# Attention and ternary feed-forward on eight cores: residual by column groups, sums ahead of attention, two kept weight blocks, an earlier scale, K by half tiles

**Profiler page.** How to read it: one execution, slowest core, us unless ns; L and a number is a source line. 1 busy time by engine, 2 the same in 40 slices (tenths; PEclk the granted TensorE clock), 3 DMA queues, 4 the chain that set the end, 5 groups by cost and what they waited for, 6 DMA issues and landing times.

```text
span 1237.7 us, 19301 instructions; the slowest of 8 cores (1224.9 to 1237.7 us)
## 1 busy us (share of the span) xinstructions
PE 1172.6 (95%) x6400; PEld 574.6 (46%) x6400; DVE 845.8 (68%) x1234; ACT 799.3 (65%) x838; POOL 147.1 (12%) x294
## 2 busy tenths in 40 slices
PE   4899999999997999999999999999999989988995
PEld 2344456666665444444444444444444434443442
DVE  2332366777767567667886887777887865968486
ACT  0352477777788655447777778766537758579945
POOL 0010122222222000001010010000001112111200
PEclk9999999999998999999999999999999999999998
DMA  9999999999989899968999999997547768697757
GB/s 298 342 338 298 315 294 283 280 276 277 271 244 323 270 342 343 330 229 275 321 311 346 345 326 301 329 310 259 177 168 225 221 173 248 190 301 224 217 187 263
DMA packets 61449, 342.54 MB, mean 277 GB/s; under 512 B 6880, under 2 KB 7136, under 8 KB 29088
## 3 DMA queue, kind: packets, MB, share of 16 engines
q1 hardware_dynamic: 38592, 225.87, 54.9%
q0 software_dynamic: 22752, 115.35, 31.6%
HBM read 328.61 MB, written 20.97 MB: 282 GB/s over the span
## 4 chain that ended last, share of the span: by engine, by line
PE 79%; DMA 10%; DVE 4%; ACT 3%; issue 3%; POOL 0%; ACTq 0%; DVEq 0%; POOLq 0%; SPq 0%
PE ps L1063 27%; PE ps L1173 14%; PE ps L1026 12%; PE ps L914 8%; PE ps L942 5%; PE ps L964 5%; PE ps L870 4%; DMA W2F<-w_sb 3%; PE ps L866 3%; DMA ST<-xT 2%; DMA WAB<-w_sb 2%; DMA RB<-x1spill 1%; DMA ST<-w_sb 1%; ACT W2I L1348 1%; PE ps L1011 1%
## 5 line engine op out<-in xcount | busy, mean ns | idle before, releaser
L1212 ACT ACTIVATE PT<-ps 128x768 bf16<-128x768 f32 (+3 forms) x176 | 148.7, 867 | 67.7 <-PE ps L942 65.4
L1063 PE MATMUL ps<-XT,OPW 128*128 128x512 bf16 x768 | 176.4, 379 | 1.9 <-ACT TG L1414 1.9
L1063 PE MATMUL ps<-XS,OPW 128*128 128x512 bf16 x768 | 171.0, 379 | 0.0
L1026 PE MATMUL ps<-XT,QNE 128*128 128x512 bf16 x704 | 154.3, 382 | 5.6 <-DVE QNE L1551 2.9
L914 PE MATMUL ps<-X,WQ 128*128 128x512 bf16 x512 | 130.2, 379 | 1.9 <-DVE QT L1532 1.3
L1196 ACT ACTIVATE ST<-ST 128x1024 f32<-128x1024 f32 (+1 forms) x67 | 95.4, 1425 | 43.6 <-DMA ST<-w_sb 43.6
L1063 PEld LDWEIGHTS ps<-XT,OPW 128*128 128x128 bf16 x768 | 75.1, 98 | 92.7 <-issue 2.3
L1063 PEld LDWEIGHTS ps<-XS,OPW 128*128 128x128 bf16 x768 | 75.2, 98 | 90.6
L1316 ACT ACTIVATE STI<-ST,SM 128x2048 int32<-128x2048 f32 x54 | 107.3, 1992 | 11.5 <-DMA ST<-w_sb 11.4
L1348 ACT ACTIVATE W2I<-W2F,SM 128x1024 int32<-128x1024 f32 (+3 forms) x87 | 97.7, 1127 | 21.0 <-DMA W2F<-w_sb 21.0
L1026 PEld LDWEIGHTS ps<-XT,QNE 128*128 128x128 bf16 x704 | 69.0, 98 | 89.4 <-issue 8.1
(11 more groups left out here) (159 smaller groups left out, 1691.6 us busy)
## 6 DMA issues: line engine op xcount, KB each, us to landing
ST<-w_sb SPq DMA_DIRECT2D x167, 1024.0 KB, 11.3
WAB<-w_sb POOLq DMA_DIRECT2D x43, 1024.0 KB, 12.3
W2F<-w_sb POOLq DMA_DIRECT2D x73, 512.0 KB, 5.7
ST<-xT SPq DMA_DIRECT2D x16, 1024.0 KB, 13.5
XR<-xq POOLq DMA_DIRECT2D x8, 1024.0 KB, 21.3
WQ<-wq_sb POOLq DMA_DIRECT2D x16, 512.0 KB, 11.9
x1spill<-XR POOLq DMA_DIRECT2D x8, 1024.0 KB, 9.8
X<-x1spill SPq DMA_DIRECT2D x24, 256.0 KB, 6.2
```

The costliest lines, as they stand in the source:

```text
L1026: mm = e.matmul(bank(b), qn(k)[:, ec * 128:(ec + 1) * 128], XT[:, ec * 1024 + hf * 512:ec * 1024 + (hf + 1) * 512], start=(ec == 0), stop= ...
L1063: mm = e.matmul(bank(q_bank(q, i)), OPA[q % 2][a][:, k_ * 128:(k_ + 1) * 128], x(k_), start=(first and k_ == 0), stop=(k_ == 7), skip_grou ...
L1212: e.activation(dst, src, AF.Exp).then_inc(ex.up(), 1)
```

**Timings so far.**

| | us |
|---|---|
| median of 3 runs | 1242.53 (1236.49 to 1332.04) |
| the profiled execution, time | 1239.39 |
| its span on the slowest core (the cores: 1224.9 to 1237.7) | 1237.7 |
| PE busy (matmul) | 1172.6 (95%) |
| DVE busy | 845.8 (68%) |
| ACT busy | 799.3 (65%) |
| POOL busy | 147.1 (12%) |
| moved by DMA | 342.54 MB, mean 277 GB/s |

**Reference program.**

```python
x = _layernorm(x + attn(x, Wq, bq, Wk, bk, Wv, bv))   # x: (4, 2048, 2048)
def ternary_quant(w):
    s = jnp.mean(jnp.abs(w))                           # one scale for the whole matrix
    return jnp.clip(jnp.round(w / s), -1.0, 1.0) * s
w1q, w3q, w2q = ternary_quant(w1), ternary_quant(w3), ternary_quant(w2)   # w1, w3: (5461, 2048)
g = jax.nn.silu(einsum('bsd,hd->bsh', x, w1q)) * einsum('bsd,hd->bsh', x, w3q)
x = _layernorm(x + einsum('bsh,dh->bsd', g, w2q))
```

**Patch.** Tiles x11, x15 and the first of WV are loaded, cast and multiplied in halves, and the first WV tile is cast on DVE; the loads of constants and of the V bias are put later. XR is loaded in four column groups of 512, the first before attention and the others at heads 0 to 11. Fourteen w1 and w3 tiles are summed ahead of attention, six of them on DVE between the evacuations of the second K and V pass; the sums in attention are spread anew. The sums go through w1's blocks 2 to 42 first and then 0 and 1, and these two stay in their slots until they are quantised. w1's scale is made at head 10. The matmul of w3's scale goes ahead of the last early w1 unit.

```diff
-    PRE = 8
-    EARLY = [3, 2, 6]
-    LATE = [3, 1, 1, 1, 2, 1, 1, 1, 2, 1, 1, 1, 2, 1, 1, 5]
+    KEPT = (NHC - 2, NHC - 1)
+    AB_TILE = ([("w1", i) for i in range(2, NHC)] + [("w1", i) for i in range(2)]
+               + [("w3", i) for i in range(KEEP, NHC)] + [("w3", i) for i in range(KEEP)])
+    PRE = 14
+    PRE_DVE = (1, 3, 5, 7, 9, 11)
+    SCALE_AT = 10
+    QUANT_AT = ((SCALE_AT, 2), (SCALE_AT, 6), (12, 2))
+    W1_2 = 50
+    LATE = [3, 2, 1, 1, 1, 2, 1, 2, 1, 1, 1, 1, 1, 1, 0, 5]
...
     def act_steps(h):
-        return (1, 6) if h < 12 else (1, 4, 6, 8) if h < 15 else (2, 4)
+        return (6, 8) if h == 0 else (1, 6) if h < 12 else (1, 4, 6, 8) if h < 15 else (2,)
     def dve_steps(h):
-        return (2, 2, 3, 6, 7) if h < 12 else (2, 6, 7) if h < 15 else (4, 5)
+        return (6, 7) if h == 0 else (2, 2, 6, 7) if h < 6 else (2, 2, 6, 7) if h == SCALE_AT else (2, 2, 3, 6, 7) if h < 15 else (4, 5)
...
-    CAST_DVE = [t for e in range(4) for t in (("wk", e), ("x", 8 + e), ("x", 12 + e))]
-    CAST_ACT = [("wv", e) for e in range(4)] + [("x", i) for i in range(8)]
+    CAST_DVE = [t for e in range(4) for t in (("wk", e), ("x", 8 + e), ("x", 12 + e))] + [("wv", 0)]
+    CAST_ACT = [("wv", e) for e in range(1, 4)] + [("x", i) for i in range(8)]
+    HALVES = (("x", 11), ("x", 15), ("wv", 0))
+    SPQ = CAST_DVE + CAST_ACT + [("a", j) for j in range(W1_2)]
+    SPQ += [("w", 2)] + [("a", j) for j in range(W1_2, plans[False].n_att - 1)]
...
-            if n == 3:
+            if n == 6:
                 e.dma_start(out=CFT[:], in_=d_cf).then_inc(cf.up(16), 16)
+            elif n == len(CAST_DVE):
+                e.dma_start(out=BV[:], in_=d_bv).then_inc(bvs.up(16), 16)
+            elif n == len(CAST_DVE) + len(CAST_ACT):
                 e.dma_start(out=CB[:], in_=d_cb).then_inc(cb.up(16), 16)
-                e.dma_start(out=BV[:], in_=d_bv).then_inc(bvs.up(16), 16)
...
-            e.dma_start(out=ST[s][:], in_=src).then_inc(st_s[s].up(16), 16)
+            if (kind, i) in HALVES:
+                e.dma_start(out=ST[s][:, 0:1024], in_=src[:, 0:1024]).then_inc(hv[HALVES.index((kind, i))].up(16), 16)
+                e.dma_start(out=ST[s][:, 1024:2048], in_=src[:, 1024:2048]).then_inc(st_s[s].up(16), 16)
+            else:
+                e.dma_start(out=ST[s][:], in_=src).then_inc(st_s[s].up(16), 16)
...
-        def load_xr(s):
+        def load_xr(s, g=0):
             w.wait_ge(kv, 16 if s < 4 else 24 if s < 6 else 32)
-            e.dma_start(out=XR[s][:], in_=d_xq[s]).then_inc(xr_s[s].up(16), 16)
+            w.wait_ge(xr_s[s], 16 * g)
+            e.dma_start(out=XR[s][:, 512 * g:512 * g + 512],
+                        in_=d_xq[s][:, 512 * g:512 * g + 512]).then_inc(xr_s[s].up(16), 16)
...
+                if u == 3 and h < 12:
+                    load_xr(2 * (h % 4), h // 4 + 1)
+                    load_xr(2 * (h % 4) + 1, h // 4 + 1)
...
+        for half in range(2):
+            w.wait_ge(cd, cd_no(("wv", 0), half))
+            for i in range(4):
+                w.wait_ge(kd, i + 1)
+                for ec in range(2 * half, 2 * half + 2):
+                    v_mm(2, i, i, ec)
...
-                if h == 11 and u == 0:
-                    w.wait_ge(qd, 24)
+                if h == SCALE_AT and u == 0:
+                    w.wait_ge(qd, 2 * SCALE_AT + 2)
                     scale_mm(0, 7)
...
         for k in range(3, NF):
             for hf in range(2):
+                if (k, hf) == (NF - 1, 1):
+                    b = (2 * NF + 5) % 8
+                    kind, hc, h2 = UNIT_OF[2 * NF - 8]
+                    w.wait_ge(si, sil_no(hc, h2) + 1)
+                    scale_mm(1, b)
                 unit("w1", k, hf)
-        b = (2 * NF + 5) % 8
-        kind, hc, hf = UNIT_OF[2 * NF - 8]
-        w.wait_ge(si, sil_no(hc, hf) + 1)
-        scale_mm(1, b)
...
+        cast("x", 11, 0)
+        cast("x", 11, 1)
+        cast("x", 15, 0)
+        cast("x", 15, 1)
+        k_evac(0, 0)
+        k_evac(0, 1)
+        cast("wv", 0, 0)
+        k_evac(0, 2)
+        cast("wv", 0, 1)
         for ci in (0, 1):
+            for i in range(0 if ci else 3, 8):
+                k_evac(ci, i)
+                if ci and i in (3, 5, 7):
+                    abs_part(PRE_DVE[(i - 3) // 2], 0)
             for i in range(8):
+                if ci and i in (2, 4, 6):
+                    abs_part(PRE_DVE[2 + i // 2], 0)
```

More of the change, by code:

```diff
@@ L251, in _build_nc @@
     xr_s, st_s = sems("xr", 8), sems("st", 5)
-    cd, ca, wq_s = sems("cd"), sems("ca"), sems("wq", 3)
+    cd, ca, wq_s, hv = sems("cd"), sems("ca"), sems("wq", 3), sems("hv", 3)
     spl_s, w2f_s, x1r_s, wab_s = sems("spl", 8), sems("w2f", 8), sems("x1r", 4), sems("wab", 5)
@@ L273, in _build_nc @@
               gp, gdv, gact, pm, cp, rn, r2, r1, sg, ni, xsum, t2, t1, sop, po, w2r, rz, bs, rb_s, xx, w2c_s] + wab_s + x1r_s + wt + gs + spl2_s + [xar_s]
-             + [cd, ca] + wq_s + xr_s + st_s + spl_s + w2f_s)
+             + [cd, ca] + wq_s + hv + xr_s + st_s + spl_s + w2f_s)
     CHUNKS = (2, 3, 0, 1)
@@ L285, in _build_nc @@
     KEEP = 5
-    AB_TILE = ([("w1", i) for i in range(NHC)] + [("w3", i) for i in range(KEEP, NHC)]
-               + [("w3", i) for i in range(KEEP)])
+    KEPT = (NHC - 2, NHC - 1)
+    AB_TILE = ([("w1", i) for i in range(2, NHC)] + [("w1", i) for i in range(2)]
+               + [("w3", i) for i in range(KEEP, NHC)] + [("w3", i) for i in range(KEEP)])
     ND = 3
@@ L331, in __init__ @@
             self.act, self.dve, self.at = {}, {}, {}
-            self.head = [self.take("act", 1) for _ in range(PRE)]
+            self.head = [self.take("dve" if j in PRE_DVE else "act", 1) for j in range(PRE)]
             self.rest = []
             if n_att:
-                self.max = [self.take("act", 1) for _ in range(n_att - PRE)]
+                self.max = [self.take("dve" if j in KEPT else "act", 1) for j in range(PRE, n_att)]
             else:
@@ L342, in __init__ @@
             for k in range(4, NF):
-                n = LATE[k - 3] if k < NF - 1 else NAB - self.next
+                n = LATE[k - 3] - (k == 4) if k < NF - 1 else NAB - self.next
                 self.late[k] = [self.take("act" if self.next < NAB - KEEP else "dve", 1) for _ in range(n)]
@@ L359, in heads @@
                     if u in act_steps(h):
-                        if not act:
+                        if not act and self.next not in KEPT:
                             j = self.take("act", 2)
@@ L363, in heads @@
                             self.at[j] = h
-                        self.act[(h, u)] = act.pop(0)
-                    if h >= 12 and u == 2 and h < HH - 1:
-                        dve += [("q", h - 12, 0), ("q", h - 12, 1)]
+                        if act:
+                            self.act[(h, u)] = act.pop(0)
+                    for k in range(3):
+                        if (h, u) == QUANT_AT[k]:
+                            dve += [("q", k, 0), ("q", k, 1)]
                     for _ in range(dve_steps(h).count(u)):
@@ L373, in heads @@
             self.rest = dve
+            assert not act and all(self.at[j] < SCALE_AT for j in range(PRE, NHC))
     plans = {False: Plan(0)}
     plans[True] = Plan(plans[False].n_att)
-    CAST_DVE = [t for e in range(4) for t in (("wk", e), ("x", 8 + e), ("x", 12 + e))]
-    CAST_ACT = [("wv", e) for e in range(4)] + [("x", i) for i in range(8)]
-    SPQ = CAST_DVE + CAST_ACT + [("a", j) for j in range(PRE + 42)]
-    for k, n in enumerate(EARLY + LATE):
+    CAST_DVE = [t for e in range(4) for t in (("wk", e), ("x", 8 + e), ("x", 12 + e))] + [("wv", 0)]
[3 more added lines that the diff above has]
+    SPQ += [("w", 2)] + [("a", j) for j in range(W1_2, plans[False].n_att - 1)]
+    for k, n in enumerate(LATE, 3):
         SPQ += [("w", k)] + [("a", len([1 for q in SPQ if q[0] == "a"]) + i) for i in range(n)]
@@ L384, in _build_nc @@
     SPQ += [("p", m) for m in range(len(WP))]
-    SLOT = [(n + 1) % 5 if n < NE else (n - NE) % 3 for n in range(len(SPQ))]
+    SLOT = [(n - NE) % 5 if n < NE else (n - NE) % 3 for n in range(len(SPQ))]
     LOAD = {}
@@ L390, in _build_nc, with cd_no @@
         LOAD[("w", NF + i)] = LOAD[("a", NAB - KEEP + i)]
+    for i in range(2):
+        LOAD[("w", i)] = LOAD[("a", KEPT[i])]
+    def cd_no(tile, half=1):
+        n = CAST_DVE.index(tile)
+        return n + 1 + sum(t in HALVES for t in CAST_DVE[:n]) + (half if tile in HALVES else 0)
     def o_bank(h, s):
@@ L698, in sp_pass @@
                 if SPQ[before[-1]] in CAST_DVE:
-                    w.wait_ge(cd, CAST_DVE.index((was, j)) + 1)
+                    w.wait_ge(cd, cd_no((was, j)))
                 elif SPQ[before[-1]] in CAST_ACT:
@@ L709, in sp_pass @@
                     w.wait_ge(qn_s, qn_no(NF + j - (NAB - KEEP)))
+                elif was == "a" and j in KEPT:
+                    w.wait_ge(qn_s, qn_no(KEPT.index(j)))
                 elif was == "a":
@@ L873, in pe_pass @@
```

(71 more changed lines are left out.)

**Outcome.** Run time went up by 1.3%.

The changed kernel is slower: median 1255.81 us (lowest 1251.94) against 1240.96 us, ratio 1.0132 with a 95% interval of 1.0102 to 1.0161, by the ratio some 16 us. Forecast were 1235 us and a range of 1227 to 1244. (The ratios in this document leave out executions that cores at a lower granted clock had made longer, and the medians hold them; the highest here were 1458.58 and 1332.04 us.)

The account below looks back on a forecast made before the run. The prediction took TensorE to bound the kernel where the change acts, with only its idle time to win. Gains of 4 and 2.5 us and 0 to 1 us, less 1 us, made about 5.5 us: 1235 us, range 1227 to 1244.

Parts of the forecast that it names:

- Residual loads, sums ahead of attention and kept w1 blocks: Around and in attention: moved DMA, ACT or DVE work that TensorE does not wait for, 0 to 1 us won.
- The start: K and V stage: loads and casts by halves start the last K matmuls some 2.5 us earlier; 4 us won that last.
- The scale's move: Early w1 stage: w3's scale matmul one unit earlier mostly removes the 2.9 us QNE wait; 2.5 us with the first scale's.
- the first scale's wait: TensorE's 0.5 us wait for SM at the first scale, expected mostly to go, within the 2.5 us counted for scales.
- The price of denser heads: Attention heads 6 to 9: the residual's half tile adds some 10% more bytes at DMA share 0.96; 1 us lost.
- The strongest way to the other side: In and ahead of attention: late loads hold ScalarE, VectorE, then TensorE; near 1247 us; slower by over 2% given 0.02.

**Why the prediction was wrong.**

The main cause of the slowdown is the order of the loads around the layer norm. The change puts the third tile that ScalarE sums between the halves of the layer norm behind w1's block 4 in a ring of five slots. So it waits for the slot of w1's block 3, which is quantised only after attention; the load went out at 424.51 us, ScalarE stood 13.1 us for it, and TensorE 13.0 us behind ScalarE. With this one tile put ahead of block 4, and nothing else changed, the kernel took 1.0023 of the time of the kernel before instead of 1.0132, some 13.5 of the 16 us, and the stage of the early w1 and w3 products 143.2 us instead of 156.3.

- "Residual loads, sums ahead of attention and kept w1 blocks move DMA and ACT or DVE work that TensorE does not wait for: 0 to 1 us." This is the step that failed: the term was put at next to nothing without a reason. TensorE does wait for this work. ScalarE and VectorE ran it in program order here, and one late tile ahead of an evacuation held ScalarE 13.1 us and TensorE 13.0 us. The prediction followed no load to the slot that it waits for.
- The start was to gain 4 us by half tiles and keep them. The last K matmuls were to start 2.5 us earlier, and K to end near 45.5 us. On the slowest cores they started at 40.84 in place of 41.77 us, 0.9 us earlier, and K ended at 48.3 in place of 50.2 us (mean of the cores). The 45.5 did not follow from the prediction's own terms either: 8.75 us of matmuls from 39.3 on end at 48. V began 2.9 us earlier (48.2 for 51.1 us), the Q projection 1.3 us earlier, and the first scores came 1.7 us later, since VectorE took the last V and Q evacuations behind sums whose tiles landed late. With the last three sums moved behind the first scores, these came 3.9 us earlier and the last Q matmul at the same time, 380.6 for 380.5 us: in this stretch the loads set the pace, with a DMA share of 1.00 from 42 to 166 us on the slowest core of both kernels.
- The scale's move was to gain 2.5 us with the first scale's wait. Right in mechanism and near in size: alone it gave a ratio of 0.9973 (0.9944 to 1.0001), not quite clear of nothing, and 2.2 us in the early w1 stage, where a wait of 2.0 us for the sums took the place of the 2.9 us for QNE. The first scale's wait of 0.5 us is still there. In the changed kernel with the one tile put right the stage is 4.8 us shorter than before; the other 2.6 us came with 20 tiles to be summed in it in place of 23 and with no wait for the sums left, which no run isolates.
- The price of denser heads was put at 1 us, in heads 6 to 9. The sign was right, the place and size were wrong: these heads kept their 15.2 to 15.5 us, as a mean of the cores from one head's Q evacuation to the next. The prediction left out heads 12 to 14, where the change puts 25 half-tile sums in place of 15. Of the loss of 9.1 us in attention, 1.6 us lie in the first two intervals between Q evacuations and 6.6 us in intervals 11 to 14 (68.4 us in place of 61.8). Interval 11 is 16.3 to 16.7 us in every kernel with the change, and interval 12 was 16.1 us before it: w1's scale is made one head earlier, and this longer interval has moved with it. Three things share the rest. Loading the two kept blocks again took 2.7 us off intervals 12 and 13. Moving the residual's loads away from the late heads took 2.6 us off them as well (and stretched interval 7 by 4.3 us). Fewer sums at heads 12 to 14, on top of the blocks, took 1.2 us off interval 13 and nothing off interval 12. Interval 12 then had 15.2 to 15.8 us on four cores and up to 19.8 us on the others, where the Q evacuation stood behind a sum whose tile landed 2.6 to 5.5 us late. Why the tiles land late on these cores alone is open.
- The strongest way to the other side was named with the right mechanism, engines standing in order behind a sum whose tile has not landed, at 1247 us. It was held for a price of bandwidth. The largest part was a wait in the order of slots, at a DMA share of only 0.62 from 400 to 440 us on the slowest core.

The saving of two loads, 2 MB, is visible (340.46 MB moved for 342.54), and it was worth nothing here: with three of five slots left for a head the load queue stood 26.7 us at a stretch, and with the blocks loaded again 2.5 us, and attention took 234.5 us in place of 236.8.

**What to carry to other kernels.**

Where tiles go through a ring of slots in one fixed order, follow each load that an in-order engine needs ahead of its critical work to the reader that frees its slot; if that reader comes late in the stage, the whole stage can wait, however idle the DMA is. What counts is which load waits: with the one tile put ahead, w1's block 4 waited up to 35.0 us for the same slot, and the stage took 143.2 us. Holding a slot from first to second use saves a transfer and leaves fewer slots to load ahead for everything behind it, so count the loads that fall due while it is held. And work moved out of one full stage has to be priced in the stage that it moves to: here three tiles off the heads gave 2.5 us back there, and the next stage, at the start of which the load queue already stood 34.8 us for one slot, took 152.2 us in place of 143.2.

**What the runs showed of the hardware that was not expected.**

Nothing of the engines themselves. Of the transfers one thing, from one execution: with four of the residual's 256 KB transfers a head in heads 0 to 5, in place of two a head in heads 0 to 11, intervals 2 to 6 between the Q evacuations of successive heads stayed at 15.2 us each and interval 7 grew from 15.2 to 19.5 us. On the slowest core the DMA share was 0.98 to 1.02 from 150 to 250 us, and TensorE then stood 3.9 us for a Q evacuation. It looks as if arrears built up over several heads behind the five slots and were paid in one of them, so that the place where a stall shows need not be the place where the bytes were too many; the queue's state was not followed head by head.
